# Transposing the halves of h by DMA in an expert FFN followed by a quantised FFN

## The diff under test

The halves of h go from `h_half` to `hT` by one transposing DMA for each slot, issued by SyncE as soon as the low half is written and the ring's slot is free. TensorE's transposes and ScalarE's copies of h are gone, and so is their PSUM bank. The writer of the next high half waits for the DMA's landing (`hT_in`) where it waited for the transposes (`trh`); the product waits for the landing where it waited for the copy. The ring has five slots instead of four, and the table of its offsets is computed by comparisons instead of a mask. The two loads of weights are issued by ScalarE, the first ahead of the loop, the second in step 1.

```diff
-RING = 4
+RING = 5
@@ SyncE
-            sp.wait_ge(x_head, 16 * (HEAD - 2))
-            sp.dma_start(w_raw[0].rearrange("p (c d) -> p c d", d=D), w1_v).then_inc(w_in[0], 16)
-            sp.wait_ge(chi_ok, E)
-            sp.wait_ge(clo_ok, E)
-            sp.dma_start(w_raw[1].rearrange("p (c f) -> p c f", f=F), w2_v).then_inc(w_in[1], 16)
+            def transpose_h(j):
+                sp.wait_ge(hlo_ok, j + 1)
+                after(sp, mm1, j - RING + 4)
+                r = j % RING
+                sp.dma_start_transpose(hT[:, r * 2 * D:(r + 1) * 2 * D].rearrange("p (n r) -> p n r", r=P),
+                                       h_half[:, :, :].rearrange("p a d -> p (a d)")).then_inc(hT_in, 16)
+            for j in range(T):
+                transpose_h(j)
@@ ScalarE
             def h_high(j, p):
-                apart(act, (ln1_nmr, j + 1), (trh, j))
+                apart(act, (ln1_nmr, j + 1), (hT_in, 16 * j))
...
-            def evacuate_h(j):
-                act.wait_ge(trh, j + 1)
-                r = j % RING
-                if j >= RING:
-                    act.wait_ge(mm1, j)
-                nc.scalar.activation(hT[:, r * 2 * D:(r + 1) * 2 * D], ps_h, ACT.Copy).then_inc(hT_ok, 1)
...
             high(2)
+            act.wait_ge(x_head, 16 * (HEAD - 2))
+            nc.scalar.dma_start(w_raw[0].rearrange("p (c d) -> p c d", d=D), w1_v).then_inc(w_in[0], 16)
@@ ScalarE, step
-                if i > 0 and slot(i + 1):
-                    evacuate_h(i + 1)
...
+                if i == 1:
+                    act.wait_ge(clo_ok, E)
+                    nc.scalar.dma_start(w_raw[1].rearrange("p (c f) -> p c f", f=F), w2_v).then_inc(w_in[1], 16)
@@ VectorE, unit_tables
-                route(nc.vector.tensor_copy(slot_i, slot_s))
-                routed_so_far()
-                route(nc.vector.tensor_scalar(ring_i, slot_i, RING - 1, None, ALU.bitwise_and))
+                for n in range(3):
+                    route(nc.vector.tensor_scalar(wraps[:, n, :], slot_s, float(RING * (n + 1)), float(RING), ALU.is_ge, ALU.mult))
+                routed_so_far()
+                route(nc.vector.tensor_reduce(wrapped, wraps.rearrange("p n j -> p j n"), AX.X, ALU.add))
+                routed_so_far()
+                route(nc.vector.tensor_tensor(ring_s, slot_s, wrapped, ALU.subtract))
@@ TensorE
-            def transpose_h(j):
-                pe.wait_ge(hlo_ok, j + 1)
-                after(pe, hT_ok, j)
-                halves_T(ps_h, h_half, trh)
@@ TensorE, step
                     if slot(i):
-                        pe.wait_ge(hT_ok, i + 1)
+                        pe.wait_ge(hT_in, 16 * (i + 1))
...
-                if slot(i + 1):
-                    transpose_h(i + 1)
```

More of the change, by code:

```diff
@@ L115, in build @@
         slot_s = q_row[:, 1, 6 * UNITS:7 * UNITS]
-        slot_i, ring_i = (q_row[:, 1, (7 + n) * UNITS:(8 + n) * UNITS].bitcast(I32) for n in range(2))
+        wraps = q_row[:, 1, 7 * UNITS:10 * UNITS].rearrange("p (n j) -> p n j", n=3)
+        wrapped, ring_s = (q_row[:, 1, (10 + n) * UNITS:(11 + n) * UNITS] for n in range(2))
         ident = sb("ident", [P, P], F16)
@@ L214, in build @@
         ps_s = [bank(0), bank(1)]
-        ps_h = bank(2).bitcast(F16)
         ps_g = bank(3).bitcast(F16)
@@ L242, in build @@
         ln1_st, ln1_mv, ln1_ve, ln1_rstd, ln1_nmr = (sem(n) for n in ("ln1_st", "ln1_mv", "ln1_ve", "ln1_rstd", "ln1_nmr"))
-        h_ok, hhi_ok, hlo_ok, trh, hT_ok = (sem(n) for n in ("h_ok", "hhi_ok", "hlo_ok", "trh", "hT_ok"))
+        h_ok, hhi_ok, hlo_ok, hT_in = (sem(n) for n in ("h_ok", "hhi_ok", "hlo_ok", "hT_in"))
         mm1, silu_ok, g_ok, ghi_ok, glo_ok = (sem(n) for n in ("mm1", "silu_ok", "g_ok", "ghi_ok", "glo_ok"))
@@ L493, in _ @@
             high(1)
-            evacuate_h(0)
             h_high(1, 1)
@@ L514, in step @@
                     nc.scalar.activation(gT[:, :], ps_g, ACT.Copy).then_inc(gT_ok, 1)
-                if i == 0:
-                    evacuate_h(1)
                 if unit(i):
@@ L690, in unit_tables @@
                 nc.vector.tensor_scalar(x_off[:, :], slot_s, float(D), None, ALU.mult).then_inc(off_ok, 1)
-                route(nc.vector.tensor_copy(slot_i, slot_s))
+                for n in range(3):
+                    route(nc.vector.tensor_scalar(wraps[:, n, :], slot_s, float(RING * (n + 1)), float(RING), ALU.is_ge, ALU.mult))
                 routed_so_far()
-                route(nc.vector.tensor_scalar(ring_i, slot_i, RING - 1, None, ALU.bitwise_and))
+                route(nc.vector.tensor_reduce(wrapped, wraps.rearrange("p n j -> p j n"), AX.X, ALU.add))
                 routed_so_far()
-                nc.vector.tensor_scalar(h_off[:, :], ring_i, float(2 * D), None, ALU.mult).then_inc(off_ok, 1)
+                route(nc.vector.tensor_tensor(ring_s, slot_s, wrapped, ALU.subtract))
+                routed_so_far()
+                nc.vector.tensor_scalar(h_off[:, :], ring_s, float(2 * D), None, ALU.mult).then_inc(off_ok, 1)
             unit_tables()
@@ L1031, in _ @@
             powers(1)
-            transpose_h(0)
             ctx_T(1, 0)
```

## The computation

```python
def expert(h, e):                       # h = layernorm(x), W = ctx[e]
    g = silu(h @ W.T); u = h @ W.T
    return (g * u) @ W.T
x = x + where(expert_of(token) == e, expert(layernorm(x), e))
def bitlinear(x, w, b): return act_quant(rms_norm(x)) @ weight_quant(w).T + b
h = gelu(silu(bitlinear(layernorm(x), w1, b1)))
x = x + bitlinear(layernorm2048(h), w2, b2)
```

## Baseline

| what | before |
|---|---|
| median of 3 runs | 398.78 us (394.95 to 399.75) |
| profiled execution: time / span | 395.99 us / 394.3 us |
| TensorE (PE) busy | 309.0 us, 78% of the span |
| VectorE (DVE) busy | 311.4 us, 79% |
| ScalarE (ACT) busy | 284.8 us, 72% |
| GpSimd (POOL) busy | 196.0 us, 50% |
| data moved by DMA | 27.72 MB, mean 70 GB/s |
| mean granted clock of TensorE | 0.937 |

### Profiler output for the unedited kernel

How to read it: one execution, slowest core, us unless ns; L and a number is a source line. 1 busy time by engine, 2 the same in 40 slices (tenths; PEclk the granted TensorE clock), 3 DMA queues, 4 the chain that set the end, 5 groups by cost and what they waited for, 6 DMA issues and landing times. The chain is left out here.

```text
span 394.3 us, 6445 instructions
## 1 busy us (share of the span) xinstructions
PE 309.0 (78%) x1930; PEld 158.2 (40%) x1930; DVE 311.4 (79%) x537; ACT 284.8 (72%) x310; POOL 196.0 (50%) x246
## 2 busy tenths in 40 slices
PE   0339599999989888797694799898989898958273
PEld 0226265455545444454331243434344343424051
DVE  5769755689989999898625989798979797979921
ACT  3745947999967677466449999979888989985400
POOL 2470557366865742222401547646556657474622
PEclk9999989999999999899699799899989999986869
DMA  6827795100240240060560000000000101010101
GB/s 242 292 57 247 283 348 206 36 2 2 38 71 2 41 70 2 0 108 2 218 101 1 2 0 28 27 27 29 27 27 3 53 2 53 2 54 0 53 2 53
DMA packets 10064, 27.72 MB, mean 70 GB/s; under 512 B 1056, under 2 KB 1072, under 8 KB 9264
## 3 DMA queue, kind: packets, MB, share of 16 engines
q0 software_dynamic: 4672, 12.59, 13.0%
q1 hardware_dynamic: 5360, 14.72, 10.0%
HBM read 23.09 MB, written 4.19 MB: 69 GB/s over the span
## 5 line engine op out<-in xcount | busy, mean ns | idle before, releaser
L1141 PE MATMUL ps<-halves,q1T 128*128 128x512 f16 x256 | 65.8, 403 | 9.1 <-issue 7.2
L1162 PE MATMUL ps<-halves,stage 128*128 128x512 f16 x256 | 59.9, 391 | 2.6 <-DVE stage L917 2.6
L1041 PE MATMUL ps<-ct,hT 128*128 x228 | 57.7, 392 | 3.5 <-issue 2.0
L1041 PE MATMUL ps<-ct,gT 128*128 x228 | 53.1, 383 | 4.1 <-ACT gT L514 1.8
L435 POOL DMA_INDIRECT out_dram<-ct,gidx x16 | 26.3, 1646 | 41.1 <-DVE ct L954 33.5
L1141 PEld LDWEIGHTS ps<-halves,q1T 128*128 128x128 f16 x256 | 24.5, 103 | 44.6 <-issue 20.6
L554 ACT ACTIVATE stage<-ps,a 128x1024 f32<-128x1024 f32 x32 | 34.7, 1108 | 10.4 <-PE ps L1144 10.2
L1155 PE MATMUL ps<-ident,stage 128*128 128x128 f16 x256 | 21.4, 250 | 22.9 <-POOL stage L431 20.1
L1162 PEld LDWEIGHTS ps<-halves,stage 128*128 128x128 f16 x256 | 25.1, 101 | 34.0 <-DVE stage L917 4.9
L930 DVE SCALAR_TENSOR_TENSOR stage<-stage,pair_s,ct 128x2048 f32<-128x2048 f32 x16 | 37.5, 2344 | 1.5 <-POOL pair_s L421 1.4
L572 ACT ACTIVATE ct<-stage 128x2048 bf16<-128x2048 f32 x16 | 30.6, 1910 | 10.5 <-DVE stage L930 10.2
(11 more groups left out here) (180 smaller groups left out, 609.3 us busy)
## 6 DMA issues: line engine op xcount, KB each, us to landing
stage<-in_L_ffn_w_dram SPq DMA_DIRECT2D x2, 4096.0 KB, 14.5
stage<-in_ctx_dram SPq DMA_DIRECT2D x4, 1024.0 KB, 8.9
x_slots<-in_L_ffn_b_dram POOLq DMA_DIRECT2D x4, 1024.0 KB, 9.6
ct<-in_L_ffn_ln_g_dram SPq DMA_DIRECT2D x1, 1024.0 KB, 4.5
ct<-in_L_ffn_ln_b_dram SPq DMA_DIRECT2D x1, 1024.0 KB, 6.6
x_slots<-in_x_dram,gidx POOLq DMA_INDIRECT x16, 3.7
out_dram<-ct,gidx POOLq DMA_INDIRECT x16, 2.8
stage<-b_s SPq DMA_DIRECT2D x6, 4.0 KB, 1.7
```

The source lines that it names most:

```text
L1041: last = nc.tensor.matmul(dst, lhsT(a * KD + k), ct[:, bass.ds(off + (b * KD + k) * D, D)], start=(n == 0 and k == 0), stop=(n == 2 and k ...
L1141: nc.tensor.matmul(ps_z[:, c], q1T[:, t * D + k * P:t * D + (k + 1) * P], w1T[:, k, c], start=(k == 0), stop=False)
L1162: last = nc.tensor.matmul(ps_o[p], q2T[p][:, k * P:(k + 1) * P], w2T[:, k, :], start=(k == 0), stop=(k == KF - 1))
```

## A guess before measuring

It took several engines as nearly full at once in the loop, with ScalarE alone the limit from 66 to 85 us; 398.8 - 4 + 3 + 10 gave near 408 us, range 393 to 438.

## Measured

The edit cost 4.4% of the run time.

| what | before | after |
|---|---|---|
| median of 4 runs | 399.26 us (394.95 to 402.03) | 415.32 us (412.86 to 417.05) |
| ratio after / before | | 1.0435, 95% interval 1.0329 to 1.0541 |
| profiled execution: time / span | 395.99 / 394.3 us | 417.05 / 415.2 us |
| busy: TensorE, VectorE, ScalarE, GpSimd | 309.0, 311.4, 284.8, 196.0 us | 309.8, 311.1, 271.1, 192.5 us |
| data moved by DMA, packets | 27.72 MB, 10064 | 31.90 MB, 26959 |

A fourth run of the kernel before is counted here. The ratio is that of fast runs alone and leaves out the slow one of the kernel before, 402.03 us, so that it is not the quotient of the medians. The change made the kernel slower by 16.1 us in the medians. ScalarE is busy 13.7 us less, and the kernel does not end sooner for it.

The account below looks back on a forecast made before the run.

Parts of the forecast that it names:

- 4 us of relief: Loop: three copies off ScalarE from 66 to 85 us, about 3 us, and perhaps 1 us more until VectorE limits.
- 3 us for the DMA's latency on the ring: Loop, single buffer h_half: waiting for the transposing DMA makes 6.7 us against a 6.4 us step, 0.3 us in nine steps.
- 6 us for three steps beside the weights' loads: From 52 to 66 us, DMA engines 0.86 loaded by the weights' 4 MB loads: three steps at 2 us each.
- 4 us for two beside the biases' loads: From 105 to 112 us, DMA engines 0.87 loaded by the biases' loads: two steps at 2 us each.
- the 2 us for each such step: Loss booked for each of three steps from 52 to 66 us, where the weights' 4 MB loads run.
- The estimate was 4.5 us to landing: Transposing DMA of h in the loop: 4.5 us, estimated from the 256 KB gather's 3.7 us, as it must move smaller pieces.
- the later issue of the weights' loads costs nothing: Weights' loads issued later: no cost, since the sums that read them start at about 66 us.

## Afterwards

### Why the prediction was right in its direction and wrong in its terms

It forecast slower, 408 us, from four terms: 4 us of relief, 3 us for the DMA's latency on the ring, 6 us for three steps beside the weights' loads, 4 us for two beside the biases' loads. The kernel took 415.3 us, 16.1 us more than before. The direction was right, and so was the main cause, transposing DMAs that meet the weights' loads; the size of every term was off. That the sum still came within 8 us of the result is in part luck: the relief and the weights' loads were booked 13.5 us too low together, the latency and the biases' loads 6.4 us too high.

**The main cause: transposing DMAs beside the weights' loads, booked at 6 us, cost 15.5.** TensorE waited 8.9 us for the transposed halves of slot 1 and 7.9 us for those of slot 3, each of which landed 13 us after its issue, as a load of 4 MB ended; undisturbed ones landed in 3.0 us. Behind each wait the granted clock stood at 0.50, and the first product took 3.59 us instead of 1.90. The two steps became 9.45 and 10.01 us longer, and 4.01 us came back in the step between. With only slots 0 to 5 put back on TensorE and ScalarE the kernel took 398.8 us, where the kernel before took 398.5 beside it. The term that failed by its size is the 2 us for each such step: no row stood behind it, and it was counted for three steps from 52 to 66 us, while one of the two collisions came at 37 to 50 us, beside the first load. The DMA shared turns with the load: 1056 packets of some 250 bytes went one for one against packets of 2 or 8 KB (685 beside 688 in 4 us). With plain copies in their place, 144 packets each, the waits fell to 3.2 and 3.1 us and the time to 404.0 us. Turns do not account for all of the 13 us: beside the first load the first packet moved more than 4 us after the issue, without a load 0.9 us after it, and the cause of that stays open.

**The relief of 4 us was nothing in the steps for which it was booked.** The step said that ScalarE was the limit from 66 to 85 us, busy 18.54 of 19.00 us, so that three copies of 1.02 us would shorten it. From unit 3 to unit 9 the units took 39.71 us before and 39.72 after. The copy lay in a hole. In the kernel before ScalarE ran it after silu, at 93.17 us for 1.02 us, while VectorE computed g (start us, duration us, engine, line, operation, tiles; lines of the kernel before):

```profile
92.61 0.68 ACT L519 ACTIVATE silu<-ps,slot_c 128x512 f32<-128x512 f32 x1
...
94.10 0.63 ACT L529 ACTIVATE g_half<-g 128x512 f16<-128x512 f32 x1
```

After, ScalarE waits there instead, and the high half of g starts 1.50 us after the start of silu, as it had started 1.49 us after it (from here on lines of the changed kernel):

```profile
100.37 0.69 ACT L516 ACTIVATE silu<-ps,slot_c 128x512 f32<-128x512 f32 x1
101.87 0.63 ACT L524 ACTIVATE g_half<-g 128x512 f16<-128x512 f32 x1 [0.82 <-DVE g L873]
```

TensorE's transposes of h lay in the same kind of hole, while ScalarE copied gT (the transposed halves of g) out of PSUM; after, the first matmul behind it waits, where the kernel before shows no wait for this unit:

```profile
106.93 0.39 PE L1036 MATMUL ps<-ct,gT 128*128 x1 [0.33 <-ACT gT L513]
```

The step that failed is the passage from a busy share to a saving. ScalarE's order did set the pace from unit 3 to unit 5: its copy of gT, silu, the high halves of g and of h and three sums of the weights followed each other, and the next copy of gT began as the last sum ended, 1.1 us after the transposes of g had ended on TensorE (84.42 + 0.61 us):

```profile
84.42 0.61 PE L1006 MATMUL ps<-ident,g_half 128*128 128x128 f16 x8
...
85.10 1.06 ACT L542 ACTIVATE halves<-stage 128x1024 f16<-128x1024 f32 x1
...
86.06 0.19 ACT L542 ACTIVATION_READ_ACCUMULATOR halves<-stage 128x1 f32 x1
86.15 1.00 ACT L513 ACTIVATE gT<-ps 128x1024 f16<-128x1024 f16 x1
```

But that order has a stop in it, the wait for VectorE's g, and the copy of h had filled that stop.

Ahead of unit 3 the change did save something, and the two collisions took it back. Unit 0 started its silu 1.37 us earlier, as a copy of 1.02 us (at 39.15 us in the kernel before) no longer stood ahead of it. Of the 4.01 us that came back before unit 2, about 1 us goes with a granted clock of 0.50 (52 to 54 us) that only the kernel before had there (the step took 11.76 us; with slots 0 to 5 put back, at a clock of 1.00, 10.73); the kernel before also had a wait of TensorE of 3.08 us ahead of the transposes of slot 2, which the changed kernel does not have. How much of the rest is the change's own saving, and how much is work done during the long wait before, no run separates.

**The DMA's latency on the single buffer of h, booked at 3 us, cost nothing.** The estimate was 4.5 us to landing, from the gather's 3.7 us for as many bytes, against 4.1 us of slack. The transposing DMA took 3.1 us in the median and fitted into the slack: the 39.72 us from unit 3 to unit 9 have no wait for it.

**The loads of biases, booked at 4 us, cost 0.65 us:** the difference between the kernels goes from 14.09 us at unit 9 to 14.74 at unit 11. Two transposing DMAs took 5.3 and 5.1 us there, and TensorE waited 1.6 and 0.4 us for them. A third, beside a later load of biases, took 5.1 us and made TensorE wait 1.1 us; the difference between the kernels stayed at 14.7 us there.

**That the later issue of the weights' loads costs nothing was right:** with that move alone the kernel took 397.1 us, beside 398.5 for the kernel before.

### What to carry to other kernels

Before work is moved off a busy engine, look in the timeline at what the engine does next: if it goes on to wait for another engine, the work filled a hole and its removal saves nothing as long as that wait takes up the time, however full the engine looks. Price a DMA on a critical path by its number of packets and by the size of the packets that other queues have in flight, not by its bytes alone: one of 3 us became one of 13 us beside a load that no one was waiting for. Where such a DMA must run, keep the first slots, which meet the loads, on the old path: that gave back 16 us here, and the kernel was then no faster than before either.

### What the runs showed of the hardware

A transposing DMA of 128 x 1024 float16 within SBUF landed in 3.0 us undisturbed, sooner than the indirect gather of 256 KB (3.7 us in the median) and later than a plain copy of the same bytes (2.2 us at the quickest, 2.8 in the median). SyncE spends 1.23 us to issue it, against 0.47 for the plain copy. Beside a load on another queue it alternated with the load packet by packet whether those had 2 KB or 8 KB, so that the larger packets slowed it more: 685 of its packets passed in 4 us of the first load, 189 in 4 us of the second. Its first packet moved 0.9 us after the issue without a load, and more than 4 us after it beside the first load. While TensorE waited 8.9 and 7.9 us for these transfers its granted clock fell to 0.50, and the eight matmuls behind each wait took 3.59 us instead of 1.90.
